# The 257th key's probabilities and values held in 128-row tiles, 96 rows of them zero, in both cross-attentions

## The chip, the cores and the metric

The kernel runs on one NeuronCore of a Trainium2 chip. The metric is the device time of one execution in microseconds (us), lower is better. TensorE (PE in the profile) does the matrix products; VectorE (DVE), ScalarE (ACT) and GpSimd (POOL) do the elementwise work; SyncE (SP) issues most of the DMA transfers. Each engine runs its own instructions in order and waits on semaphores that the others raise.

## The reference, cut to what matters

The program is two layers of a Perceiver over 32 batches of 32 tokens, width 512. Each layer adds a cross-attention over 257 context rows, a self-attention and a feed-forward part. The two cross-attentions are what the change touches:

```python
# layer 0: 16 heads of 32, keys and queries L2-normalised
attn = softmax(einsum('bhqd,bhkd->bhqk', q, k) + attn_bias)      # 257 keys
oup  = einsum('bhqk,bhkd->bhqd', attn, v)                         # then @ Wo + bo
# layer 1: one head of 512, masked
attn = softmax(where(mask == 0, -inf, Q @ K.T / sqrt(512)))       # 257 keys
out  = (attn @ V) @ Wo.T + bo
```

257 keys are two tiles of 128 and one key left over. The rest (a causal linear attention, a top-2-of-8 mixture of experts, a causal self-attention, a feed-forward layer with a 4-bit rounding) is not touched.

## The kernel before, in words

The program is four phases, one after the other, with a barrier between them.

Phase A (tiles named `pa_`) does layer 0 up to the routing; phase B (`pb_`) the experts; phase C (`pc_`) layer 1's cross-attention and self-attention; phase D (`pd_`) the last feed-forward layer. The 1024 tokens are 8 tiles of 128 rows, and a tile holds 4 batches.

In phase A a loop runs over the 8 tiles. Each iteration has 20 slots (`SLOTS`), a fixed software pipeline: in slot k an engine does its share of several things at once, in the order in which the function `iteration` writes them. On TensorE a slot k holds, in this order:

- `scores(i, k)` (L339): one product 128x257 of unit k. A unit is one batch of the tile with 4 heads, so a tile has 16 units (`UNITS`).
- `probs_transposed(i, k-2)` (L348, L349, L350): the normalised probabilities `pn` of a unit are turned, two tiles of 128 keys and then the tail. The tail is one key; DVE spreads it with a one-hot row over 32 columns (one for each batch of the whole input), so that the turned tail `pTtail` has 32 rows, of which the row of the own batch holds the probabilities and 31 are zero.
- `values(i, k-3)` (L360, L361, L362): the products of values and probabilities, three that are accumulated in the same PSUM columns: keys 0 to 127, keys 128 to 255, and the tail. The tail's product (L362) has the 32 rows of `vtail` (the 257th value row of every batch) as its left side and the 32 rows of `pTtail` as its right.
- one step of the previous tile's `chain` (output projection, linear attention, routing), one of the next tile's `queries` (L327, L367, L426), one key half's `keys_transposed` (L317) and one `projected` half (L60, L61, L62: keys or values of the next tile, twelve products 128x512 in fp32r).

ACT copies the turned probabilities out of PSUM (`probs_copy`, L507 and L508) and does the exponentials; DVE adds the bias and takes the maximum (L698) and scales the probabilities (L705, L707, L709). The products of L339, L348 to L350, L360 to L362 are in fp32, and the trace shows each fp32 product as two TensorE passes, so that 128 calls of L362 are x256.

The operand order of a product is `matmul(out, left, right)`; the left side is loaded as weights (LDWEIGHTS, PEld in the profile), the right side streams. The profile writes the shape of the loaded side as rows*columns: 128*128 is the full array, 32*128 has 32 rows (a sum over 32), 128*32 has 32 columns.

In phase C two tiles of tokens run side by side (r = 0 and 1), 4 pairs in all. In stage "o" (L1646, L1649) a tile's output starts with the tail, `pTtail` (32 rows) against `ctx_tail` (the 257th context row of each batch, 32x512), and then 8 products with 32 columns, four of them at a time beside each other in the array.

The constants are loaded by SP at the start of a phase. DVE clears some tiles with memsets at the start of phases A and C, and raises `init` for those that others wait for: PE, ACT, POOL and DVE itself wait for 4 in phase A, POOL for 2 in phase C.

Of the kernel before, what the change touches and what calls it, by code (L numbers as in the profile page):

```python
# [11 lines left out]
ACT = mybir.ActivationFunctionType  # L12
AX = mybir.AxisListType

P = 128
B, LQ, LK, D = 32, 32, 257, 512
T = B * LQ
TILES = T // P
# [11 lines left out]
KH = 2  # L30
# [70 lines left out]
def phase_a(nc, A, X, XN3T, chosen, slot_of, xs_dram, xs_out):  # L101
    with ExitStack() as ctx:
        sb = lambda n, s, d=F32: ctx.enter_context(nc.sbuf_tensor("pa_" + n, s, d))
# [9 lines left out]
        ctx_tail = sb("ctx_tail", [P, C, B])  # L113
        keysT = [sb(f"keysT{j}", [P, C, LK]) for j in range(BT)]
        vals = [[sb(f"vals{j}_{h}", [P, D]) for h in range(KH)] for j in range(BT)]
        vtail = sb("vtail", [B, D])
        ktailT = sb("ktailT", [P, C, B])
        kraw = [sb(f"kraw{r}", [P, D]) for r in range(2)]
        ksq = [sb(f"ksq{r}", [P, D]) for r in range(2)]
# [17 lines left out]
        rsum = [sb(f"rsum{r}", [P, 1]) for r in range(2)]  # L137
        pn = [sb(f"pn{r}", [P, KH * P + B]) for r in range(2)]
        pT = [sb(f"pT{r}", [P, KH * P]) for r in range(2)]
        pTtail = [sb(f"pTtail{r}", [B, P]) for r in range(2)]  # L140
        onehot = sb("onehot", [P, B, B])
        bq = sb("bq", [P, D])
        bo = sb("bo", [P, D])
# [118 lines left out]
        with nc.Block() as block:  # L262
# [36 lines left out]
            def _(pe):  # L299
# [109 lines left out]
                def queries(i, k):  # L409

                    if k == AT["xT1"]:
                        if isinstance(i, int) and i == -1:
                            pe.wait_ge(w_in, 16 * len(consts))
                            pe.wait_ge(init, 4)
                        pe.wait_ge(xn_ready, norms(i, 1) + 1)
                        turn(i, "xT1", xn)
                    if k == AT["q"]:
                        project(i, "q", [xnT1[:, c, :] for c in range(C)], [wq[:, c, :] for c in range(C)])
                    if k == AT["qT"]:
                        pe.wait_ge(qhat_ready, i + 2)  # L420
                        turn(i, "qT", qs)
# [42 lines left out]
            def _(act):  # L464
# [38 lines left out]
                def probs_copy(i, u):  # L503
                    m, r = UNITS * i + u, u % 2
                    act.wait_ge(pt_full, m + 1)
                    act.wait_ge(pv_done, turn_before(m, u))
                    act.activation(pT[r][:], pt_ps[:, 0:KH * P], ACT.Copy).then_inc(pt_copied, 1)  # L507
                    act.activation(pTtail[r][:], pt_ps[0:B, KH * P:KH * P + P], ACT.Copy).then_inc(pt_tail, 1)  # L508

                def iteration(i, own, nxt, past):  # L510
                    for k in range(SLOTS):
# [28 lines left out]
                    act.wait_ge(wkv_in[m], 16)  # L540
                    act.activation(w[0][:], w_raw[m], ACT.Copy).then_inc(w_hi, 1)

                act.wait_ge(init, 4)
                act.activation(qscale[:], qscale[:], ACT.Exp).then_inc(scale_ready, 1)
                iterations(act, iteration)

# [1 line left out]
            def _(pool):  # L548
# [63 lines left out]
                            scatter(i)  # L612

                pool.sem_inc(xn3_stored, 1)
                pool.wait_ge(init, 4)
                iterations(pool, iteration)

            @block.vector
            def _(dve):
# [214 lines left out]
                def tail_norm():  # L834

                    dve.wait_ge(tail_n2, 1)
                    norm2_of(qsq[0:B, :], qn2[0:B, :]).then_inc(tail_n2, 1)
                    dve.wait_ge(tail_inv, 1)
                    dve.tensor_tensor(heads(qs[0:B, :]), heads(s_ps[0][0:B, :]), spread(qinv[0:B, :], B), ALU.mult)\
                       .then_inc(tail_hat, 1)  # L840
                    step(dve.tensor_copy(vtail[:], s_ps[1][0:B, :]))

                def iteration(i, own, nxt, past):
                    step.restart()
# [21 lines left out]
                            norm2(half[0], half[1], half[3])  # L866

                dve.memset(qblock[:], 0.0).then_inc(init, 1)
                step(dve.memset(eps[:], 1e-5))
                dve.memset(mhalf[:], -0.5).then_inc(init, 1)  # L870
                step(dve.memset(chosen[:], 0.0))
# [4 lines left out]
                    dve.tensor_tensor(lo[:], w_raw[m], cast(hi[:]), ALU.subtract).then_inc(w_lo, 1)  # L876
                dve.wait_ge(c_in, 16 * len(first_consts))
                dve.tensor_scalar(qscale[:], qscale[:], float(np.log(100.0)), None, ALU.min).then_inc(init, 1)
                dve.wait_ge(init, 4)
                dve.wait_ge(scale_ready, 1)  # L880
                iterations(dve, iteration)

# [572 lines left out]
def phase_c(nc, A, X, XN3T, prefetch):  # L1455
    with ExitStack() as ctx:
# [16 lines left out]
        av_b = sb("av_b", [HK, 1])  # L1473
        causal = sb("causal", [P, P])
        own_batch = sb("own_batch", [P, TILES, B])
        ctx_tail = sb("ctx_tail", [B, D])
        ctxT = two("ctxT", [P, BT, C, LK])
        keys = two("keys", [P, BT, KH, D])
        mask = two("mask", [P, LK], I32)
# [6 lines left out]
        prob = two("prob", [P, LK]) + [sb(f"prob{r}", [P, P]) for r in (2, 3)]  # L1486
        nmax, total, inv = four("nmax", [P, 1]), four("total", [P, 1]), four("inv", [P, 1])
        pn = two("pn", [P, KH * P + B]) + [sb(f"pn{r}", [P, P]) for r in (2, 3)]
        pT, pTtail = two("pT", [P, KH * P]) + [sb(f"pT{r}", [P, P]) for r in (2, 3)], two("pTtail", [B, P])
        o, oT = two("o", [P, D]), two("oT", [P, C, P])  # L1490
        qk, va = late("qk", [HK, 2, P]), late("va", [P, HK])
        zT = late("zT", [HK, P])
# [27 lines left out]
        def iterations(eng, body):  # L1520

            body(0, own=True, past=False)
            with eng.Fori(1, PAIRS) as i:
                body(i, own=True, past=True)
            body(PAIRS, own=False, past=True)

        def each(stage, i, own, past):
            for name in STAGES:
                if name in OF_SELF:
                    if past:  # L1530
                        for r in (2, 3):
                            stage(name, i - 1, r)
                elif own:
                    for r in (0, 1):
                        stage(name, i, r)

        with nc.Block() as block:
# [154 lines left out]
            @block.scalar  # L1692
            def _(act):
                def stage(name, i, r):
                    ps = bank[r]
                    if name == "s":
                        act.wait_ge(l_ready[r], i + 1)
                        act.activation(prob[r][:], logit[r][:], ACT.Exp, bias=nmax[r][:],
                                       accum_out=total[r][:]).then_inc(p_ready[r], 1)
                    if name == "pT":  # L1700
                        act.wait_ge(full[r], turn(i, name) + 1)
                        act.activation(pT[r][:], ps[:, 0:KH * P], ACT.Copy)
                        act.activation(pTtail[r][:], ps[0:B, KH * P:KH * P + P], ACT.Copy).then_inc(freed[r], 1)
                    if name == "o":
                        act.wait_ge(full[r], turn(i, name) + 1)
                        act.activation(o[r][:], ps[:], ACT.Copy).then_inc(freed[r], 1)
                    if name == "s2":
                        act.wait_ge(l_ready[r], i + 1)
                        act.activation(prob[r][:, 0:P], logit[r][:, 0:P], ACT.Exp, bias=nmax[r][:],
                                       accum_out=total[r][:]).then_inc(p_ready[r], 1)  # L1710
                    if name == "pT2":
                        act.wait_ge(full[r], turn(i, name) + 1)
                        act.activation(pT[r][:, 0:P], ps[:, 0:P], ACT.Copy).then_inc(freed[r], 1)

                iterations(act, lambda i, own, past: each(stage, i, own, past))

            @block.gpsimd
# [28 lines left out]
            def _(dve):  # L1746
# [107 lines left out]
                    dve.sem_inc(freed[r], 1)  # L1854
                dve.memset(eps[:], 1e-5).then_inc(init, 1)
                dve.memset(mhalf[:], -0.5).then_inc(init, 1)
                dve.wait_ge(w_first, 16 * len(first_consts))
                for dst, b in ((bq_wide, bq), (bv_wide, bv)):
                    dve.tensor_copy(dst[:], per_chunk(b)).then_inc(wide, 1)
# [421 lines left out]
def laid_out(np_, x):  # L2281
# [29 lines left out]
        "ffn_w": c_(np_.stack([x["L1_ffn_w_gate"].reshape(FC, P, D), x["L1_ffn_w_up"].reshape(FC, P, D),  # L2311
                               x["L1_ffn_w_down"].reshape(C, P, FC, P).transpose(2, 1, 0, 3).reshape(FC, P, D)], 1)
                     .reshape(FFN_TILES, P, D)),
        "ctx": ctx, "ctx_tail_rows": c_(ctx[:, LK - 1]), "mask": x["mask_BxSxS2_ik0"].reshape(TILES, P, LK),
        "l1_wq": rows(x["L1_xattn_Wq"]), "l1_wk": rows(x["L1_xattn_Wk"]), "l1_wv": rows(x["L1_xattn_Wv"]),
        "l1_wo": cols(x["L1_xattn_Wo"]), "l1_bq": tall(x["L1_xattn_bq"]), "l1_bk": tall(x["L1_xattn_bk"]),
        "l1_bv": tall(x["L1_xattn_bv"]), "l1_bo": wide(x["L1_xattn_bo"]),
# [55 lines left out]
```

## Time and profile before

| | |
|---|---|
| median of 3 runs | 1870.66 us (1864.69 to 1872.14) |
| the profiled execution's own time | 1867.37 us |
| its span, first to last instruction | 1865.6 us |
| mean granted TensorE clock | 0.927 of full |
| PE busy | 1643.7 us (88%) |
| DVE busy | 1166.6 us (63%) |
| ACT busy | 594.3 us (32%) |
| POOL busy | 569.9 us (31%) |
| DMA over the span | 106 GB/s mean |

Busy time is the time in which an engine had at least one instruction under way. Matmuls are pipelined and the profile models their ends, so the duration of one matmul says less than the distance from its start to the next one's start. Phase A ends near 790 us, phase B near 1312 us and phase C near 1567 us of the span. The chain that ended last was followed back by the profile only through phase D.

### The profile page before, as it was taken

What the parts mean: (1) busy time and instruction counts of PE and PEld (TensorE: products, weight loads), DVE (VectorE), ACT (ScalarE), POOL (GpSimd) and SP (SyncE); (2) the same over time, 40 slices, a digit from 0 to 9 for tenths busy, and PEclk for the clock granted to TensorE, in tenths of its full rate; (3) what the DMA queues carried; (4) which work ended last, traced back from release to release, by engine and by line L of the source; (5) the groups of instructions that cost most, each with busy time, mean ns of one, the idle gap of its engine ahead of it and who ended that gap; (6) DMA issues with size and microseconds to landing.
All of it is one profiled execution on the core that took longest, in us unless ns stands there. A gap on an engine that the chain in (4) does not pass through costs nothing. (4 is left out here: it accounts for less than half of the span.)

```text
span 1865.6 us, 25430 instructions
## 1 busy us (share of the span) xinstructions
PE 1643.7 (88%) x8562; PEld 1300.2 (70%) x8562; DVE 1166.6 (63%) x2602; ACT 594.3 (32%) x1276; POOL 569.9 (31%) x417
## 2 busy tenths in 40 slices
PE   6999999999999999839888999994698885588987
PEld 2777777777777777627677888883455553587876
DVE  2445565656565656748887999994233455377772
ACT  2434343444334343312223556561000001412121
POOL 2644343534344444021111222124000001623242
PEclk9989999999999999959999999997698897699998
DMA  5220102020201010023323787883814450400000
GB/s 213 79 80 22 70 24 80 23 79 22 71 31 69 32 67 12 11 89 130 122 93 133 282 305 278 310 278 107 317 67 179 150 198 18 135 7 6 11 6 17
DMA packets 74655, 196.86 MB, mean 106 GB/s; under 512 B 7088, under 2 KB 26544, under 8 KB 67152
## 3 DMA queue, kind: packets, MB, share of 16 engines
q1 hardware_dynamic: 62512, 170.15, 25.5%
q10 hardware_dynamic: 9504, 17.31, 2.8%
q0 software_dynamic: 2560, 8.39, 1.4%
q8 instruction: 45, 0.74, 0.2%
q14 instruction: 34, 0.28, 0.0%
HBM read 173.02 MB, written 39.58 MB: 114 GB/s over the span
## 5 line engine op out<-in xcount | busy, mean ns | idle before, releaser
L560 POOL TENSOR_TENSOR pa_kinv<-pa_kn,pa_mhalf 128x16 f32<-128x16 f32 x64 | 186.3, 2910 | 270.9 <-DVE pa_kn L631 270.5
L698 DVE CUSTOM_DVE_ANT_0 pa_logit<-pa,pa_bias 128x257 f32<-128x257 f32 x128 | 54.0, 423 | 147.4 <-issue 146.4
L1282 POOL TENSOR_TENSOR pb_hid_lo<-pb_gated,pb_hid_hi 128x256 fp32r<-128x256 f32 x60 | 69.0, 1164 | 216.1 <-ACT pb_hid_hi L1246 215.5
L60 PE MATMUL pb<-pb_xn_hi,pb_w_lo 128*128 128x256 f32 (+1 forms) x368 | 121.7, 331 | 9.7 <-DVE pb_w_lo L1312 9.7
L1312 DVE TENSOR_TENSOR pb_w_lo<-pb_raw,pb_w_hi 128x2048 fp32r<-128x2048 f32 x51 | 124.0, 2434 | 8.4 <-ACT pb_w_hi L1192 8.4
L60 PE MATMUL pd<-pd_wgu_hi,pd_xT_lo 128*128 128x352 f32 x256 | 91.6, 358 | 36.2 <-DVE pd_xT_lo L2205 13.6
L500 ACT ACTIVATE pa_prob<-pa_logit,pa_nmax 128x257 f32<-128x257 f32 x128 | 65.4, 511 | 182.2 <-DVE pa_nmax L698 182.0
L61 PE MATMUL pb<-pb_xn_lo,pb_w_hi 128*128 128x256 f32 (+1 forms) x368 | 120.3, 327 | 0.0
L62 PE MATMUL pb<-pb_xn_hi,pb_w_hi 128*128 128x256 f32 (+1 forms) x368 | 119.9, 326 | 0.0
L1192 ACT ACTIVATE pb_w_hi<-pb_raw 128x2048 fp32r<-128x2048 f32 x51 | 97.5, 1916 | 58.0 <-PE pb L62 42.9
L60 PE MATMUL pa<-pa_wk_hi,pa_ctx_lo 128*128 128x512 f32 x256 | 109.5, 428 | 0.0
L60 PE MATMUL pa<-pa_wv_hi,pa_ctx_lo 128*128 128x512 f32 x256 | 107.3, 419 | 0.0
L62 PE MATMUL pa<-pa_wk_hi,pa_ctx_hi 128*128 128x512 f32 x256 | 101.4, 396 | 0.0
L62 PE MATMUL pa<-pa_wv_hi,pa_ctx_hi 128*128 128x512 f32 x256 | 101.2, 395 | 0.0
L61 PE MATMUL pa<-pa_wk_lo,pa_ctx_hi 128*128 128x512 f32 x256 | 100.8, 394 | 0.0
L61 PE MATMUL pa<-pa_wv_lo,pa_ctx_hi 128*128 128x512 f32 x256 | 100.4, 392 | 0.0
L477 ACT ACTIVATE pa_ksq<-pa 128x512 f32<-128x512 f32 x64 | 38.2, 597 | 166.2 <-PE pa L62 166.2
L61 PE MATMUL pd<-pd_wgu_lo,pd_xT_hi 128*128 128x352 f32 x256 | 89.6, 350 | 0.0
L62 PE MATMUL pd<-pd_wgu_hi,pd_xT_hi 128*128 128x352 f32 x256 | 89.6, 350 | 0.0
L554 POOL TENSOR_TENSOR pa_ctx_lo<-pa_ctx_raw,pa_ctx_hi 128x1024 fp32r<-128x1024 f32 x32 | 77.2, 2411 | 23.8 <-ACT pa_ctx_hi L470 23.8
L60 PEld LDWEIGHTS pb<-pb_xn_hi,pb_w_lo 128*128 128x128 f32 x368 | 71.7, 195 | 15.6 <-issue 9.8
L60 PEld LDWEIGHTS pd<-pd_wgu_hi,pd_xT_lo 128*128 128x128 f32 x256 | 54.1, 211 | 39.2 <-issue 32.5
(373 smaller groups left out, 4361.7 us busy)
## 6 DMA issues: line engine op xcount, KB each, us to landing
pb_raw<-experts SPq DMA_DIRECT2D x51, 1024.0 KB, 6.0
pc_ctxT<-ctxT SPq DMA_DIRECT2D x8, 2056.0 KB, 11.7
pa_ctx_raw<-ctxT SPq DMA_DIRECT2D x32, 512.0 KB, 4.0
pc_keys<-ctx SPq DMA_DIRECT2D x32, 512.0 KB, 12.7
pb_q_raw<-ffn_w ACTq DMA_DIRECT2D x33, 256.0 KB, 2.8
quantised<-pb_q_turn ACTq DMA_DIRECT2D x33, 256.0 KB, 2.5
XN3T<-expert_rows SPq DMA_DIRECT2D x15, 512.0 KB, 6.4
XN3T<-b SPq DMA_DIRECT2D x15, 512.0 KB, 5.2
```

The costliest lines, as they stand in the source:

```text
L60: pe.matmul(out, ll, rh, start=start, stop=False)
L61: pe.matmul(out, lh, rl, start=False, stop=False)
L62: return pe.matmul(out, lh, rh, start=False, stop=stop)
L477: act.activation(ksq[h][:], k_ps[:], ACT.Square).then_inc(k_sq, 1)
L500: act.activation(prob[r][:], logit[r][:], ACT.Exp, bias=nmax[r][:], scale=-1.0, accum_out=psum_[r][:]).then_inc(p_ready, 1)
L554: pool.tensor_tensor(ctx_lo[j % 2][:], ctx_raw[j % 2][:], cast(ctx_hi[j % 2][:]), ALU.subtract)\
L560: pool.tensor_tensor(dst, src, mhalf[0:src.shape[0], :], ALU.pow).then_inc(done, 1)
L698: dve.tensor_tensor_reduce(logit[r][:], s_ps[r][:, 0:LK], bias[:], -1.0, 3e38, ALU.add, ALU.min, nmax[r][:]).then_inc(l_ready, 1)
L1192: act.activation(w[m][0][:], raw[m][:], ACT.Copy).then_inc(w_hi[m], 1)
L1282: pool.tensor_tensor(hT[1][:, o, :], h[:, o, :], cast(hT[0][:, o, :]), ALU.subtract).then_inc(hid_lo, 1)
L1312: dve.tensor_tensor(w[m][1][:], raw[m][:], cast(w[m][0][:]), ALU.subtract).then_inc(w_lo[m], 1)
```

## The change

Both tails get tiles of 128 rows. In phase A `vtail` becomes 128x512 and `pTtail` 128x128; DVE clears them once at the start (three memsets), and afterwards only rows 0 to 31 are written, by the same instructions as before. In phase C `pTtail` becomes 128x128, cleared once by two memsets, and `ctx_tail` 128x512, whose 96 further rows come as zeros from the host's array. L362 and L1646 thereby sum over 128 rows, 96 of which add zero. `init` is raised more often, and the waits for it are adapted; ACT gets a wait for it in phase C.

```diff
-        vtail = sb("vtail", [B, D])
+        vtail = sb("vtail", [P, D])
...
-        pTtail = [sb(f"pTtail{r}", [B, P]) for r in range(2)]
+        pTtail = [sb(f"pTtail{r}", [P, P]) for r in range(2)]
...
-                            pe.wait_ge(init, 4)
+                            pe.wait_ge(init, 6)
...
-                    act.activation(pTtail[r][:], pt_ps[0:B, KH * P:KH * P + P], ACT.Copy).then_inc(pt_tail, 1)
+                    act.activation(pTtail[r][0:B, :], pt_ps[0:B, KH * P:KH * P + P], ACT.Copy).then_inc(pt_tail, 1)
...
-                    step(dve.tensor_copy(vtail[:], s_ps[1][0:B, :]))
+                    step(dve.tensor_copy(vtail[0:B, :], s_ps[1][0:B, :]))
...
                 dve.memset(qblock[:], 0.0).then_inc(init, 1)
+                step(dve.memset(vtail[:], 0.0))
+                for r in range(2):
+                    dve.memset(pTtail[r][:], 0.0).then_inc(init, 1)
                 step(dve.memset(eps[:], 1e-5))
...
-        ctx_tail = sb("ctx_tail", [B, D])
+        ctx_tail = sb("ctx_tail", [P, D])
...
-        pT, pTtail = two("pT", [P, KH * P]) + [sb(f"pT{r}", [P, P]) for r in (2, 3)], two("pTtail", [B, P])
+        pT, pTtail = two("pT", [P, KH * P]) + [sb(f"pT{r}", [P, P]) for r in (2, 3)], two("pTtail", [P, P])
...
-                        act.activation(pTtail[r][:], ps[0:B, KH * P:KH * P + P], ACT.Copy).then_inc(freed[r], 1)
+                        act.activation(pTtail[r][0:B, :], ps[0:B, KH * P:KH * P + P], ACT.Copy).then_inc(freed[r], 1)
...
+                act.wait_ge(init, 4)
                 iterations(act, lambda i, own, past: each(stage, i, own, past))
...
                 dve.memset(mhalf[:], -0.5).then_inc(init, 1)
+                for r in range(2):
+                    dve.memset(pTtail[r][:], 0.0).then_inc(init, 1)
...
-        "ctx": ctx, "ctx_tail_rows": c_(ctx[:, LK - 1]), "mask": ...
+        "ctx": ctx, "ctx_tail_rows": np_.concatenate([ctx[:, LK - 1], np_.zeros((P - B, D), np_.float32)], 0), "mask": ...
```

No instruction of TensorE, ACT, POOL or SP changes its place; only shapes change there. On DVE memsets come in at the start of phase A, ahead of the splits of the weights (`pa_wk_lo`, `pa_wv_lo`):

```order
 L868 MEMSET pa_qblock 128x2048
-L869 MEMSET pa_eps 128x1
-L870 MEMSET pa_mhalf 128x16
-L871 MEMSET chosen 128x8
-L872 MEMSET pa_ones 128x128
-L876 TENSOR_TENSOR pa_wk_lo<-XN3T,pa_wk_hi 128x2048
+L869 MEMSET pa_vtail 128x512
+L871 MEMSET pa_pTtail 128x128 x2
+L872 MEMSET pa_eps 128x1
+L873 MEMSET pa_mhalf 128x16
+L874 MEMSET chosen 128x8
+L875 MEMSET pa_ones 128x128
+L879 TENSOR_TENSOR pa_wk_lo<-XN3T,pa_wk_hi 128x2048
```

Three memsets stand between `pa_qblock` and `pa_eps`; all that followed follows in the same order.

## Rows read from the trace of the kernel before

**Rows 1.** Windows: length, busy PE, PEld, DVE, ACT, POOL; clock; DMA share; GB/s
```profile
172.00:260.00 88.00, 86.06 (x441) 67.49 (x440) 50.25 (x172) 36.66 (x101) 36.18 (x22) 0.98 0.15 49
1420.00:1560.00 140.00, 123.51 (x734) 71.39 (x733) 65.80 (x168) 13.38 (x46) 7.64 (x20) 0.87 0.36 135
```

**Rows 2.** Waits of PE in 172 to 790 us: total, times, longest
```profile
PE pa L348 <- DVE pa_pn L709: 11.0, 6, 1.9
```

**Rows 3.** Timeline of PE from 300 us: start, duration, engine, line, op
```profile
300.52 0.27 PE L350 MATMUL pa<-pa_ident,pa_pn 128*32 128x128 f32 x1
300.63 0.39 PE L360 MATMUL pa<-pa_pT,pa_vals 128*128 128x128 f32 x2
300.86 0.39 PE L361 MATMUL pa<-pa_pT,pa_vals 128*128 128x128 f32 x2
301.17 0.48 PE L362 MATMUL pa<-pa_pTtail,pa_vtail 32*128 32x128 f32 x2
301.58 1.09 PE L382 MATMUL pa<-pa_xnT,pa_aq 128*64 128x128 f32 x8
```

**Rows 4.** Timeline of PE from 313 us, a product with 64 rows
```profile
313.93 0.48 PE L388 MATMUL pa<-pa_qk 64*128 64x128 f32 x2
314.34 0.50 PE L60 MATMUL pa<-pa_wv_hi,pa_ctx_lo 128*128 128x512 f32 x1
```

**Rows 5.** Timeline of PE from 355 us, a projection behind a tail
```profile
355.06 0.50 PE L60 MATMUL pa<-pa_wv_hi,pa_ctx_lo 128*128 128x512 f32 x1
355.40 0.40 PE L61 MATMUL pa<-pa_wv_lo,pa_ctx_hi 128*128 128x512 f32 x1
355.64 0.39 PE L62 MATMUL pa<-pa_wv_hi,pa_ctx_hi 128*128 128x512 f32 x1
```

**Rows 6.** Timeline of PE from 362 us, an iteration's opening
```profile
362.99 3.59 PE L367 MATMUL pa<-pa_wo,pa_oT 128*128 128x512 f32 x8
366.42 0.60 PE L317 MATMUL pa<-pa_ident,pa_khat 128*128 128x128 f32 x4
```

**Rows 7.** Timeline from 346 us: probabilities ready on DVE, turned on PE
```profile
348.40 0.35 DVE L709 TENSOR_SCALAR pa_pn<-pa_prob,pa_rsum 128x256 f32<-128x256 f32 x1
...
353.79 0.27 PE L348 MATMUL pa<-pa_ident,pa_pn 128*128 128x128 f32 x1
```

**Rows 8.** Timeline from 740 us, the last tile
```profile
750.12 0.66 PE L327 MATMUL pa<-pa_ident,pa_xn 128*128 128x128 f32 x4
...
750.61 0.60 PE L339 MATMUL pa<-pa_keysT,pa_qblock 128*128 128x257 f32 x2
751.05 0.27 PE L348 MATMUL pa<-pa_ident,pa_pn 128*128 128x128 f32 x1
...
752.73 0.25 ACT L508 ACTIVATE pa_pTtail<-pa 32x128 f32<-32x128 f32 x1
...
753.12 0.30 PE L348 MATMUL pa<-pa_ident,pa_pn 128*128 128x128 f32 x1
```

**Rows 9.** Timeline of PE in phase C, stage "o", full and half clock
```profile
1385.96 1.12 PE L1646 MATMUL pc<-pc_ctx_tail,pc_pTtail 32*128 32x512 f32 x2 [0.29 <-ACT pc_pTtail L1703]
1387.02 1.92 PE L1649 MATMUL pc<-pc_keys,pc_pT 128*32 128x512 f32 x16
...
1430.85 2.07 PE L1646 MATMUL pc<-pc_ctx_tail,pc_pTtail 32*128 32x512 f32 x2
1432.85 3.64 PE L1649 MATMUL pc<-pc_keys,pc_pT 128*32 128x512 f32 x16
```

**Rows 10.** Timeline of DVE near the start
```profile
3.28 0.17 DVE L872 MEMSET pa_ones<- 128x128 f32 x1
8.20 2.29 DVE L876 TENSOR_TENSOR pa_wk_lo<-XN3T,pa_wk_hi 128x2048 fp32r<-128x2048 f32 x1 [4.75 <-ACT pa_wk_hi L541]
```

**Rows 11.** Window of phase C (columns of Rows 1)
```profile
1360.00:1370.00 10.00, 10.00 (x106) 6.89 (x105) 4.39 (x14) 1.20 (x4) 0.00 (x0) 1.00 0.01 2
```

**Rows 12.** Tile pa_pn: ns min/median/max of one, first and last start
```profile
L707 DVE TENSOR_SCALAR pa_pn<-pa_onehot,pa_prob,pa_rsum x128: 299/300/2179, 87.5 to 781.8; 128x32 f32 x80, 128x32 f32<-128x32 f32 x48
```

More of the change, by code:

```diff
@@ L541, in _ @@
                     act.activation(w[0][:], w_raw[m], ACT.Copy).then_inc(w_hi, 1)
-                act.wait_ge(init, 4)
+                act.wait_ge(init, 6)
                 act.activation(qscale[:], qscale[:], ACT.Exp).then_inc(scale_ready, 1)
@@ L614, in _ @@
                 pool.sem_inc(xn3_stored, 1)
-                pool.wait_ge(init, 4)
+                pool.wait_ge(init, 6)
                 iterations(pool, iteration)
@@ L878, in _ @@
                 dve.tensor_scalar(qscale[:], qscale[:], float(np.log(100.0)), None, ALU.min).then_inc(init, 1)
-                dve.wait_ge(init, 4)
+                dve.wait_ge(init, 6)
                 dve.wait_ge(scale_ready, 1)
@@ L2313, in laid_out @@
                      .reshape(FFN_TILES, P, D)),
-        "ctx": ctx, "ctx_tail_rows": c_(ctx[:, LK - 1]), "mask": x["mask_BxSxS2_ik0"].reshape(TILES, P, LK),
+        "ctx": ctx, "ctx_tail_rows": np_.concatenate([ctx[:, LK - 1], np_.zeros((P - B, D), np_.float32)], 0), "mask": x["mask_BxSxS2_ik0"].reshape(TILES, P, LK),
         "l1_wq": rows(x["L1_xattn_Wq"]), "l1_wk": rows(x["L1_xattn_Wk"]), "l1_wv": rows(x["L1_xattn_Wv"]),
```

## The prediction

> **What bounds the kernel now.** I read the windows first, since the share of busy time over the whole span mixes four phases. In a steady iteration of phase A, 88 us long, TensorE has work under way for 86.06 us, DVE for 50.25, ACT for 36.66 and POOL for 36.18, at a granted clock of 0.98 (the 2.4 GHz level nearly throughout) [rows 1]. So phase A is bound by TensorE, and what is taken from TensorE's stream there shortens it, as long as the others keep up. The waits of TensorE say where they don't: over 618 us it waits 11.0 us in 6 places for the probabilities of L709, once in an iteration [rows 2]. That is the iteration's opening, behind the 3.43 us of the output projection (L367, 362.99 to 366.42 [rows 6]), on whose result DVE's normalisation and logits wait. Everywhere else the reader should look for distance between "ready" and "used": the probabilities scaled at 348.40 to 348.75 are turned at 353.79, 5.0 us later [rows 7]. Of the stretch 1420 to 1560 us of phase C TensorE is busy for 123.5 of 140 us, at a clock of 0.87 [rows 1]: mostly TensorE, not wholly.
>
> Last, the timeline of TensorE, pass by pass. I read distances from start to start, not durations, because ends are modelled and passes overlap. This is where the change is priced.
>
> **The 32-row product in phase A.** L350 to L360 is 0.11 us for one pass. Six passes (L360, L361, L362, two each) at that pace would take 0.66 us. From the start of L360 (300.63) to the start of what follows L362 (301.58) it is 0.95 us [rows 3]. The extra 0.29 us stands at the 32-row product: L361's pair goes on for 0.31 us instead of 0.22 before L362 starts (entry, 0.09), and L362's pair for 0.41 instead of 0.22 (0.19: half between its two passes, half at the exit). The columns, operand type and PSUM bank are those of L360 and L361; what differs is the number of rows. A second witness: L388, with 64 rows, also takes 0.41 us for its pair before the next starts [rows 4]. So I read the loss as one of a part-height product, at three places: going in, between its two passes, coming out. With 128 rows L362 should look like L361.
>
> Something more hangs on the product behind it, which starts slowly as well. Four transposes behind L362 take 0.49 us (750.12 to 750.61 [rows 8]) instead of 4 x 0.11 = 0.44: 0.05. A projection's first pass takes 0.34 us to its second, which then takes 0.24 to the third [rows 5]: 0.10.
>
> Counts from the program's order: 8 tiles x 16 units = 128 calls. Behind the tail come transposes 45 times, a product of 256 columns or more with 128 rows 39 times, another 128-row product 28 times, a 64-row product 14 times (L388 and the linear attention's output); two units at the edges I leave out. Sum:
> - 128 x 0.29 = 37.1 us for entry, second pass and exit;
> - less 14 x 0.09 = 1.3 us, where the change from 128 to 64 rows is still paid at the exit;
> - behind it 45 x 0.05 + 39 x 0.10 + 28 x 0.03 = 7.0 us (0.03 is my middle between 0 and the 0.05 of the transposes).
> That is 42.8 us of TensorE's time.
>
> What of it reaches the end? In the openings nothing is lost: between the output projection, from which the wait hangs, and the turned probabilities of unit 1 no tail product runs, so the waits of 11.0 us neither shrink nor grow. In steady slots a tail's 0.33 us comes off a distance of some microseconds [rows 7]. The last tile is different. It has no next tile's projections between its units, and a unit takes 2.07 us (L348 at 751.05 and 753.12); the second of these starts 0.14 us behind the end of ACT's copy (L508, 752.73 + 0.25 [rows 8]). There the latency through ACT sets the pace for part of the units. I take half of its 16 x 0.33 = 5.3 us as lost: 2.7. Phase A: 40.1 us.
>
> Bounds. No trace of before shows the padded L362. From above, the nearest row is L361 with the same columns, which the sum uses; if the units at half clock count double (the first at about 90 us) it is 2 us more. From below: if the 32-row form were not the cause, nothing is gained; a loss would need the padded product to be slower than 0.41 us a pair, for which no 128x128 row stands. I take the value of L361.
>
> **Phase C.** L1646's two passes of 512 columns take 1.06 us at full clock (1385.96 to 1387.02) and 2.00 at half (1430.85 to 1432.85) [rows 9]. The plain 128-row pass of 512 columns is 3.43 / 8 = 0.43 us [rows 6], so a pair is 0.86, or 1.72 at half clock. Gain 0.20 or 0.28, and an entry of 0.09 or 0.16 (the phase A price, once and nearly twice). Eight calls, three at full and five at half clock: 3 x 0.29 + 5 x 0.44 = 3.1 us. By the 88% that TensorE is busy there I count 2.5. Bounds 0 and 3.1.
>
> **What the change adds.** Memsets on DVE: six times the 0.17 us of the 128x128 one, 1.0 us, in front of the rest. DVE stands idle for 4.75 us before the first weight split, waiting for ACT [rows 10]; without that cover they cost 1.0. In phase C two of them, 0.3 us, lie before the first weights arrive, where TensorE had nothing either. The tail's constant grows by 192 KB. From 1360 to 1370 us TensorE is 10.00 of 10 us busy while DMA is at 0.01 [rows 11]: the constants were in before they were asked for, so this costs nothing. ACT's new wait comes long after the memsets. ACT's copies keep their shapes. Zero.
>
> **Sum.** 40.1 + 2.5 = 42.6 us less than the profiled execution's 1867.4 (span 1865.6): 1824.8. The median shown is 3.3 us above that execution, so what is measured lies between 1825 and 1828; I say 1826.
>
> **Two rules weighed.** The rows say that a pair with 32 rows takes 0.41 us and one with 128 rows 0.22 [rows 3]. The Trainium skill, "TensorE: Matmul & The Clock Gate", section "Why this matters for your kernels", says that a single product with K=32 takes the same time as one with K=128. By that rule padding brings nothing; it is the first rival below, and the trace does not agree. The skill's "TensorEngine Tiling (Array Packing)", section "Key Properties", says that changing the tiling mode drains the engine. Entry and exit of L362 agree, the 32-column product only in part: from L350, 128 rows by 32 columns, to L360 it is 0.11 us, no drain. By the rule taken for columns as well the transposes would go on paying, which changes nothing in the sum.
>
> **Rivals.**
> - *Nothing is gained: 1867.* If the 0.29 us belonged to the third product of an accumulation, or to its operand's late copy, padding would leave it. For it: L362 is always the last of three. Against it: L388 shows the same 0.41 with 64 rows and no accumulation. Chance 0.04.
> - *The others set the pace sooner: 1846.* If DVE, ACT or POOL were within 0.3 us in half of the slots, half of 42.6, or 21, would be lost. For it: the last tile looks like that, and the openings' wait. Against it: 50.25 of 88 us busy and 5.0 us of distance. Chance 0.14.
> - *Slower: 1880.* L707 takes 300 ns in the median and 2179 at most [rows 12]. My reading is that POOL's split of the context, running at the same time, stretches it by 1.9 us. With shorter slots DVE's instructions meet POOL's otherwise. There are 32 splits (4 for each tile), and I count 7 meetings as there already, one for each opening. If the other 25 stretched one each, with nothing between it and TensorE, and L707's own 0.3 us were waited for again, that is 25 x 2.2 = 55 us against 42.6 gained: 1880. It decides from 20 further meetings on the path. Against it: those meetings are in slots with microseconds of distance. Chance 0.02.
> - My forecast: 0.80.
>
> **How the numbers follow.** This kernel can be told from no change at about 0.5%, 9 us. The forecast and the half-gain case are faster by more: 0.94; of the first rival all is "same", 0.04; slower 0.02. Range: the forecast's own error is about 8 us (runs of before spread over 7.5 us, the followers' 7.0 us, phase C's 2.5 and the last tile's 2.7 may each fall out otherwise): 1817 to 1835. To leave no more than 2 in 10 out I go up to the half-gain case: 1817 to 1845.
>
> **What would show it.** In the profile after: L362 as 128*128; from L361 to L362 0.22 us for the pair instead of 0.31; from L362 to its follower 0.22 to 0.23; an iteration of phase A about 82.5 to 83 us instead of 88; the first product of phase B some 40 us earlier; the openings' waits still about 1.8 us each. If pairs stay at 0.41, the cause was not the rows. If they fall and the iteration does not, the wait lines of PE will name who is late. If phase B or D changes its length, that is none of this change's doing.

## The result, and the profile after

The changed kernel takes 1811.5 us in the median of 4 runs (1810.3 to 1816.0), the kernel before 1867.7 us of 4 (1859.0 to 1872.1). The ratio is 0.971, with a 95% interval of 0.968 to 0.974. On a second occasion, against 23 runs of before, the same kernels gave 1811.6 and 1867.7 us, ratio 0.971 (0.968 to 0.974). The change is worth 54 us by the ratio and 56 by the medians; the sum of the prediction had 42.6. The forecast of 1826 us was 14.5 us too high, and 1811.5 lies below the range of 1817 to 1845.

First the place that the sum was made for, the timeline of TensorE in phase A of the changed kernel (start, duration, engine, line, op, shape of the loaded side):

```profile
283.76 0.39 PE L360 MATMUL pa<-pa_pT,pa_vals 128*128 128x128 f32 x2
283.98 0.39 PE L361 MATMUL pa<-pa_pT,pa_vals 128*128 128x128 f32 x2
284.21 0.39 PE L362 MATMUL pa<-pa_pTtail,pa_vtail 128*128 128x128 f32 x2
284.52 1.09 PE L382 MATMUL pa<-pa_xnT,pa_aq 128*64 128x128 f32 x8
...
291.39 0.39 PE L362 MATMUL pa<-pa_pTtail,pa_vtail 128*128 128x128 f32 x2
291.62 0.60 PE L317 MATMUL pa<-pa_ident,pa_khat 128*128 128x128 f32 x4
```

L361's pair now takes 0.23 us to L362, where it took 0.31 [rows 3]; L362's pair 0.23 us to L317. In front of a product with 64 columns (L382) it takes 0.31 us: a price at the exit stays. So it does in front of one with 64 rows:

```profile
295.81 0.39 PE L361 MATMUL pa<-pa_pT,pa_vals 128*128 128x128 f32 x2
296.03 0.39 PE L362 MATMUL pa<-pa_pTtail,pa_vtail 128*128 128x128 f32 x2
296.35 0.48 PE L388 MATMUL pa<-pa_qk 64*128 64x128 f32 x2
296.77 0.53 PE L60 MATMUL pa<-pa_wv_hi,pa_ctx_lo 128*128 128x512 f32 x1
297.12 0.40 PE L61 MATMUL pa<-pa_wv_lo,pa_ctx_hi 128*128 128x512 f32 x1
```

The windows of the changed kernel (length, busy PE, PEld, DVE, ACT, POOL, granted clock, DMA share, GB/s) answer to [rows 1]:

```profile
16.00:776.50 760.50, 724.09 (x3843) 574.37 (x3842) 451.75 (x1548) 304.41 (x825) 332.61 (x207) 0.98 0.15 54
92.00:104.00 12.00, 11.57 (x60) 10.04 (x61) 6.56 (x26) 5.20 (x16) 1.76 (x3) 0.86 0.15 45
...
1280.00:1517.00 237.00, 215.60 (x1295) 134.71 (x1296) 103.19 (x259) 20.17 (x65) 12.15 (x32) 0.91 0.44 167
1383.00:1397.00 14.00, 12.85 (x57) 4.46 (x57) 4.93 (x18) 3.46 (x12) 0.98 (x4) 0.76 0.31 113
```

The same places in the kernel before:

```profile
15.30:819.80 804.50, 770.43 (x3844) 593.65 (x3844) 452.47 (x1549) 305.04 (x826) 332.96 (x207) 0.97 0.15 51
92.00:104.00 12.00, 11.53 (x38) 9.04 (x39) 4.14 (x20) 2.79 (x10) 0.74 (x2) 0.57 0.14 45
...
1322.40:1568.70 246.30, 225.12 (x1296) 137.54 (x1296) 103.36 (x259) 18.88 (x64) 12.15 (x32) 0.87 0.43 159
1427.00:1441.00 14.00, 12.40 (x43) 3.19 (x44) 2.61 (x11) 2.86 (x11) 0.00 (x0) 0.52 0.19 57
```

Read the first row of each: phase A, from its first to its last matmul, went from 804.5 to 760.5 us (761.1 without the rounding of the window). The last of these matmuls, the routing's, starts at 819.8 us; the 790 us given for phase A's end ahead of the prediction are the end of the last tile's units. The third: phase C from 246.3 to 237 us. Phases B (452 us) and D (279 us) and the gaps between the phases are the same to 1 us. So the profiled executions differ by 43 us in phase A and 9 in phase C; the changed kernel's profiled run, 1816.0 us, is the slowest of its four, hence 51 there and 54 to 56 in the medians.

The second and fourth rows show what the prediction had taken as given: the granted clock. At about 92 to 104 us (the first units of phase A) it went from 0.57 to 0.86, and at the output stage of a pair in phase C from 0.52 to 0.76, with TensorE about as busy as before.

The waits of TensorE in the steady iterations (total, times, longest):

```profile
PE pa L348 <- DVE pa_pn L709: 11.0, 6, 1.9
PE pa L348 <- ACT pa_pTtail L508: 3.3, 6, 1.4
```

The openings' wait is the same as in [rows 2], as foreseen. That for ACT's copy grew by 2 us.

### The profile page after: what moved, and what is told of

The parts are those of the page before. It is cut to its first block and busy times, and to the rows that moved or that the text cites. A ratio compares the mean times of both kernels' runs of the same rounds, so it can differ in the third digit from the quotient of the medians.

```text
span 1814.2 us, 25436 instructions
## 1 busy us (share of the span) xinstructions
PE 1586.8 (87%) x8562; PEld 1276.9 (70%) x8562; DVE 1167.5 (64%) x2607; ACT 594.2 (33%) x1276; POOL 568.8 (31%) x417
## 5 line engine op out<-in xcount | busy, mean ns | idle before, releaser
L560 POOL TENSOR_TENSOR pa_kinv<-pa_kn,pa_mhalf 128x16 f32<-128x16 f32 x64 | 186.5, 2914 | 240.8 <-DVE pa_kn L631 240.5
L1285 POOL TENSOR_TENSOR pb_hid_lo<-pb_gated,pb_hid_hi 128x256 fp32r<-128x256 f32 x60 | 69.1, 1165 | 216.0 <-ACT pb_hid_hi L1249 215.5
L60 PE MATMUL pb<-pb_xn_hi,pb_w_lo 128*128 128x256 f32 (+1 forms) x368 | 120.3, 327 | 9.7 <-DVE pb_w_lo L1315 9.7
L60 PE MATMUL pd<-pd_wgu_hi,pd_xT_lo 128*128 128x352 f32 x256 | 91.8, 359 | 35.8 <-DVE pd_xT_lo L2211 13.6
L61 PE MATMUL pb<-pb_xn_lo,pb_w_hi 128*128 128x256 f32 (+1 forms) x368 | 119.0, 323 | 0.0
L60 PE MATMUL pa<-pa_wk_hi,pa_ctx_lo 128*128 128x512 f32 x256 | 108.3, 423 | 0.0
L60 PE MATMUL pa<-pa_wv_hi,pa_ctx_lo 128*128 128x512 f32 x256 | 106.9, 418 | 0.0
L61 PE MATMUL pa<-pa_wv_lo,pa_ctx_hi 128*128 128x512 f32 x256 | 100.8, 394 | 0.0
L61 PE MATMUL pa<-pa_wk_lo,pa_ctx_hi 128*128 128x512 f32 x256 | 99.9, 390 | 0.0
L61 PE MATMUL pd<-pd_wgu_lo,pd_xT_hi 128*128 128x352 f32 x256 | 89.8, 351 | 0.0
L60 PEld LDWEIGHTS pb<-pb_xn_hi,pb_w_lo 128*128 128x128 f32 x368 | 70.9, 193 | 15.3 <-issue 9.8
L60 PEld LDWEIGHTS pd<-pd_wgu_hi,pd_xT_lo 128*128 128x128 f32 x256 | 54.1, 211 | 38.9 <-issue 32.1
```

The lines of the kernel that those rows point to most:

```text
L60: pe.matmul(out, ll, rh, start=start, stop=False)
L61: pe.matmul(out, lh, rl, start=False, stop=False)
L560: pool.tensor_tensor(dst, src, mhalf[0:src.shape[0], :], ALU.pow).then_inc(done, 1)
L1285: pool.tensor_tensor(hT[1][:, o, :], h[:, o, :], cast(hT[0][:, o, :]), ALU.subtract).then_inc(hid_lo, 1)
```

## The experiments

Two theories stood against each other. *Price*: the change is worth what the part-height products cost on TensorE at a given clock; the rest of the 54 us is chance. *Clock*: part-height products also keep TensorE longer at its lower level of 1.2 GHz, and padding gives that back. To tell them apart I use one number for each phase: the time from its first to its last matmul, and within it the time at the lower level (granted clock 0.5), summed from the trace's clock records. A bound TensorE loses half of that time, so length minus half of it is the phase at equal clock. TensorE isn't bound in the closing of phase A, where every trace has 22 to 28 us at 0.5; that shifts the rows nearly alike (kernels with the same phase A agree within 1.5 us). Phase C's column at equal clock is itself the test there: it stays within 214.7 to 215.9 us in every kernel that does all the work.

| kernel | A | at 0.5 | A, equal clock | C | at 0.5 | C, equal clock |
|---|---|---|---|---|---|---|
| before, first profile | 804.5 | 47.7 | 780.6 | 246.3 | 62.0 | 215.3 |
| before_look1 | 805.6 | 49.0 | 781.1 | 243.9 | 56.2 | 215.8 |
| before_look2 | 805.5 | 49.0 | 781.0 | 243.4 | 55.6 | 215.6 |
| c_only | 796.5 | 31.8 | 780.6 | 238.7 | 47.6 | 214.9 |
| a_only | 757.5 | 30.7 | 742.2 | 245.9 | 61.6 | 215.1 |
| changed, first profile | 761.1 | 35.4 | 743.4 | 237.2 | 42.6 | 215.9 |
| after_again | 757.0 | 28.8 | 742.6 | 236.5 | 42.0 | 215.5 |
| tail64 | 801.6 | 45.5 | 778.9 | 243.9 | 56.1 | 215.9 |
| tail_twice | 784.2 | 28.8 | 769.8 | 237.3 | 42.8 | 215.9 |
| c_last32 | 761.1 | 35.3 | 743.5 | 240.5 | 49.3 | 215.9 |
| c_last128 | 757.4 | 28.8 | 743.0 | 239.7 | 48.6 | 215.4 |
| c_none | 754.5 | 23.8 | 742.6 | 235.9 | 51.6 | 210.1 |
| rows128 | 754.7 | 34.1 | 737.7 | 241.5 | 53.7 | 214.7 |
| rows_a | 757.1 | 41.0 | 736.6 | 236.8 | 42.3 | 215.7 |

**The change again (after_again)**, no edit.

> The changed kernel against the kernel before, on one chip, in 5 rounds. If the 51 us by which the two profiled executions differ are the change's doing, the ratio is 0.972 (1867 to 1815), give or take 0.002. If some 10 us of it were the luck of one execution, it is 0.977 (42.6 us, the sum of my forecast).

Measured: 1811.6 us, ratio 0.971 (0.968 to 0.974), as by the first alternative (0.972), not the second (0.977). The 54 us are not the luck of one execution.

**Phase A alone (a_only).**

```diff
-        ctx_tail = sb("ctx_tail", [P, D])
+        ctx_tail = sb("ctx_tail", [B, D])
...
-        pT, pTtail = ..., two("pTtail", [P, P])
+        pT, pTtail = ..., two("pTtail", [B, P])
```

> Padded tail in phase A alone, phase C as before. Theory of the sum (the part-height product costs its own 0.29 us and what follows it): phase A 43 us shorter, the time 43 us below the kernel before, phase C as long as before (246 us from its first to its last matmul) with half-clock stretches of 13.65 us around its 32-row products. Rival (the clock in phase C depends only on where the phase lies in time, which has now moved by 43 us): phase C 237 us as in the changed kernel, and the time about 50 us below.

Measured: 1819.1 us, ratio 0.973 (0.971 to 0.976): 49 us, 6 more than the theory had. Phase A is 47 us shorter, 38 at equal clock; the rest is its clock. Phase C 245.9 us, and its output stage as before:

```profile
1276.00:1522.00 246.00, 225.11 (x1296) 137.54 (x1296) 103.50 (x259) 18.88 (x64) 12.16 (x32) 0.87 0.43 159
1381.00:1395.00 14.00, 12.85 (x43) 3.21 (x44) 2.22 (x9) 2.94 (x12) 0.00 (x0) 0.52 0.24 79
```

So phase C's clock does not depend on where the phase lies in time: 46 us earlier it is as low as before. The rival falls.

**Phase C alone (c_only)**, the other half of the diff.

> Padded tail in phase C alone, phase A as before. Theory (32-row products of 512 columns keep TensorE at the 1.2 GHz level for longer): phase C about 237 us instead of 246, half-clock stretches at the output stage 6.8 us instead of 13.7, the time 9 us below the kernel before. Rival (only the direct price of 3 us; the rest of phase C's gain was chance): phase C 243 us, the time 3 us below.

Measured: 1855.7 us, ratio 0.995 (0.993 to 0.997), 9 us by the ratio and 12 by the medians. Its 12 executions lie at 1852 to 1856 us (seven) and at 1863 to 1867 (five); the profiled one, 1855.0, is of the lower group, with 31.8 us at 0.5 in a phase A that nothing had changed. Phase C alone, 238.7 against 243.4 to 246.3 us, is 5 to 8 us shorter.

```profile
1317.00:1556.00 239.00, 217.77 (x1295) 136.51 (x1296) 103.30 (x259) 20.16 (x65) 12.15 (x32) 0.90 0.44 164
1422.00:1436.00 14.00, 12.80 (x58) 4.46 (x57) 5.00 (x19) 3.45 (x12) 0.93 (x3) 0.76 0.32 104
```

The clock theory's stretches of 6.8 us, and its phase C to 2 us. In the table, C at equal clock is 215 to 216 us with and without padding: all that phase C gains is the clock, and its direct price is nil.

**64 rows (tail64).**

```diff
-        vtail = sb("vtail", [P, D])
+        vtail = sb("vtail", [HK, D])
```

and the same for `pTtail` and `ctx_tail` (HK is 64).

> Both tails in tiles of 64 rows. Theory (any product of part height pays at entry, between its passes and at exit): L362's pair to its follower 0.41 us as with 32 rows, phase A 804 us, the time within 5 us of the kernel before; if the low clock in phase C goes with the number of rows, it may come down by part of the 9 us. Rival (the price depends on how many rows are left out): a distance between 0.22 and 0.41 us, and a time between the two kernels.

Measured: 1862.3 us, ratio 0.997 (0.995 to 0.999). Its timeline:

```profile
305.00 0.39 PE L361 MATMUL pa<-pa_pT,pa_vals 128*128 128x128 f32 x2
305.31 0.48 PE L362 MATMUL pa<-pa_pTtail,pa_vtail 64*128 64x128 f32 x2
305.73 0.66 PE L317 MATMUL pa<-pa_ident,pa_khat 128*128 128x128 f32 x4
```

0.31 and 0.42 us, as with 32 rows. The price does not depend on how many rows are missing. Phase A is 801.6 us, 2 less at equal clock than before, and the time 5 us below the kernel before. Here L362 and L388 have the same height, and stand behind each other:

```profile
309.98 0.39 PE L361 MATMUL pa<-pa_pT,pa_vals 128*128 128x128 f32 x2
310.30 0.48 PE L362 MATMUL pa<-pa_pTtail,pa_vtail 64*128 64x128 f32 x2
310.62 0.38 PE L388 MATMUL pa<-pa_qk 64*128 64x128 f32 x2
310.94 0.53 PE L60 MATMUL pa<-pa_wv_hi,pa_ctx_lo 128*128 128x512 f32 x1
311.30 0.40 PE L61 MATMUL pa<-pa_wv_lo,pa_ctx_hi 128*128 128x512 f32 x1
```

The same place in the kernel before, with 32 and then 64 rows (the two lines between are [rows 4]):

```profile
313.20 0.39 PE L361 MATMUL pa<-pa_pT,pa_vals 128*128 128x128 f32 x2
313.51 0.48 PE L362 MATMUL pa<-pa_pTtail,pa_vtail 32*128 32x128 f32 x2
...
314.68 0.39 PE L61 MATMUL pa<-pa_wv_lo,pa_ctx_hi 128*128 128x512 f32 x1
```

Count the changes of height from the start of L361 to the start of L61. Before has three (128 to 32, to 64, to 128) and takes 1.48 us. This trace has two and takes 1.32; the changed kernel has two as well (128, 128, 64, 128) and takes 1.31 (295.81 to 297.12). With both products at 128 rows (rows_a, below: 292.22 to 293.12) there is none, and it is 0.90. So a change of height costs 0.19 to 0.21 us, and a product of part height costs nothing of its own: behind one of its own height L388's second pass starts 0.11 us behind its first, as in a full product, and behind another height 0.21 us. What looked like a slow second pass is the second half of the price of entry. In phase C the output stage is at 0.52 again.

**How much of TensorE's time reaches the end (tail_twice).**

```diff
-                    pe.matmul(out, vtail[:, fs], pTtail[u % 2][:], start=False, stop=True).then_inc(pv_done, 1)
+                    pe.matmul(out, vtail[:, fs], pTtail[u % 2][:], start=False, stop=False)
+                    pe.matmul(out, vtail[:, fs], pTtail[u % 2][:], start=False, stop=True).then_inc(pv_done, 1)
```

> The changed kernel with phase A's tail product issued twice (the tail is counted twice in the sum, so the output is another one). It measures how much of TensorE's time in phase A reaches the end. Theory (TensorE bounds every slot but the openings): 128 more pairs of 0.22 us, phase A 28 us longer than in the changed kernel (785 to 789 us), the time 1840. Rival (DVE, ACT or POOL set the pace in half of the slots): 14 us, the time 1826.

Measured: 1841.1 us, ratio 0.985 (0.982 to 0.987) against the kernel before, 29.6 us more than the changed kernel's 1811.5. Phase A at equal clock is 27 us longer (769.8 against 742.6) for 128 pairs of 0.22 us, 28 us. The rival that the other engines set the pace in half of the slots (the prediction's 1846) is refuted: nearly all of TensorE's time in phase A counts, even after the change.

**Where the tail stands in phase C (c_last32, c_last128).** Phase A is padded in both; the tail of phase C comes behind the 8 products of 32 columns, with 32 and with 128 rows.

```diff
-                        pe.matmul(ps[:], pTtail[r][:], ctx_tail[:], start=True, stop=False, skip_group_check=True)
                         for h in range(KH): ...
+                        mm = pe.matmul(ps[:], pTtail[r][:], ctx_tail[:], start=False, stop=True, skip_group_check=True)
```

> Phase A padded; in phase C the tail has 32 rows as before, but is added behind the 8 products of 32 columns instead of ahead of them. Theory (32-row products at the output stage keep the clock at 1.2 GHz, wherever they stand in it): half-clock stretches of 13.7 us in the middle pairs, phase C 245 us. Rival (what counts is that the first matmuls of the stage have full height): stretches of 6.8 us, phase C 238 us.

> The changed kernel with phase C's padded tail behind the 8 products of 32 columns. With the 32-row tail in that place phase C was 240.5 us. Theory (rows and place both matter): stretches of 6.8 us at most and phase C 236 to 238 us. Rival (a stage that opens with products of 32 columns holds the clock down by itself): 240 us or more, with a stretch of 10 us or longer.

Measured, one run each: phase C 240.5 and 239.7 us. The windows of the second output stage, c_last32 first:

```profile
1383.00:1397.00 14.00, 12.85 (x57) 4.52 (x57) 4.69 (x18) 3.46 (x12) 0.76 (x3) 0.76 0.28 104
```

```profile
1379.00:1393.00 14.00, 12.83 (x57) 4.47 (x57) 4.75 (x18) 3.46 (x12) 0.81 (x3) 0.76 0.31 105
```

Both have 0.76. My theory that 32-row products hold the clock down wherever they stand was wrong: behind the others they don't, in the two middle pairs (in the last pair of c_last32 the stretch was 10 us). The theory of c_last128 had its stretches right and the phase 2 us too short. Its rival, that a stage which opens with products of 32 columns holds the clock down, is wrong too: with the tail last and 128 rows high the output stages have stretches of 6.8, 6.8 and 6.8 us, the changed kernel's. Both phases have 6 to 7 us more at 0.5 than its 42.6. In c_last128 they lie behind the output stages: the stretch behind the last pair is 6.8 us instead of 3.4, and the phase's end has 3.9 instead of 1.1. In c_last32 half of them lie in the last pair (10.2 instead of 6.8), the rest at the end (4.7).

So look at the two middle pairs. Their stretches are 13.7 us in the five traces with a part-height product ahead of the rest (the kernel before three times, a_only, tail64), and 6.8 us in all nine others: full height ahead, none, or the tail behind at either height. Where the phase lies in time doesn't sort them: it starts at 1276 to 1325 us in the first group and at 1273 to 1317 in the second. In these pairs a part-height product ahead of the rest, while the clock is down, keeps it down for longer; that is shown, how it does so is not.

The trace of c_last128 also says what the padded product pays in this stage. Once it stands between a product of 32 columns and a full one:

```profile
1341.79 1.13 PE L1654 MATMUL pc<-pc_ctx_tail,pc_pTtail 128*128 128x512 f32 x2
1342.76 0.60 PE L1575 MATMUL pc<-pc_ident,pc_o 128*128 128x128 f32 x4
```

That is 0.97 us, where it is 1.05 with products of 32 columns on both sides: a switch on one side only.

**No tail in phase C (c_none)**, the tail's product taken out, the 257th key missing from layer 1's cross-attention, so that the output is another one.

> The changed kernel without phase C's tail product (the 257th key is left out of layer 1's cross-attention, so the output is another one). Theory (the 32-row products held the clock down; the padded ones cost their columns alone): stretches of 6.8 us as in the changed kernel, phase C 7 to 10 us shorter than its 237 us (8 pairs of 0.86 us, some at half clock). Rival (the padded product is what lifts the clock, by filling the array for 2 us): without it the stretches are 13.7 us again and phase C is 237 to 240 us.

Measured, one run: stretches of 6.8 us, clock 0.76 in the output stages, and 5 to 6 us less at equal clock. Phase C as a whole is only 1.3 us shorter (235.9), because 9 us more of it were at 0.5: 5.5 in its opening, 3.5 at its end. The padded product doesn't lift the clock by being there; the 32-row one, ahead of the rest, keeps it down.

**The other part-height products (rows128, rows_a).** Phase A's `qk`, `numT` and `ao` on 128 rows (rows_a), and phase C's `qk`, `zT` and `ao` as well (rows128).

```diff
-        qk = sb("qk", [HK, 2 * P])
+        qk = sb("qk", [P, 2 * P])
...
-        numT = sb("numT", [HK, P])
+        numT = sb("numT", [P, P])
```

> The changed kernel with the products of 64 rows (L388 and the output of the linear attention in phase A, the scores and the output of the self-attention in phase C) on tiles of 128 rows too, 64 of them zero. Theory (any part-height product pays 0.3 to 0.4 us): in phase A 16 of them, 5 us; in phase C 16 of them, 5 us at full clock and more if the clock comes back sooner; together 8 to 12 us, the time 1800 to 1804. Rival (in phase C they are in chains of waits and the gain there is hidden): 5 us, 1807.

> The changed kernel with the 64-row products of phase A alone (L388 and the linear attention's output) on 128 rows, phase C as in the changed kernel. Theory (phase A saves 5 us at equal clock, as the trace with all of them padded shows, and that kernel lost it again to the clock in phases B and C): phase C 237 us, the time 1806 to 1808. Rival (what is gained in phase A is given back as half-clock time later whatever phase C does): 1811 or more.

Measured: rows128 1819.1 us, ratio 0.973 (0.970 to 0.975), no better than the changed kernel and 15 us above what the theory had at most. rows_a 1811.1 us, ratio 0.970 (0.967 to 0.972), as the rival had it. The timeline of rows_a shows that the products did become cheaper: L388's pair takes 0.15 us to the next start, where [rows 4] has 0.41.

```profile
292.22 0.39 PE L361 MATMUL pa<-pa_pT,pa_vals 128*128 128x128 f32 x2
292.44 0.39 PE L362 MATMUL pa<-pa_pTtail,pa_vtail 128*128 128x128 f32 x2
292.66 0.39 PE L388 MATMUL pa<-pa_qk 128*128 128x128 f32 x2
292.81 0.47 PE L60 MATMUL pa<-pa_wv_hi,pa_ctx_lo 128*128 128x512 f32 x1
293.12 0.40 PE L61 MATMUL pa<-pa_wv_lo,pa_ctx_hi 128*128 128x512 f32 x1
```

The 0.15 us is less than a full pair's 0.22, since L60 starts early here and then takes 0.31 to L61. Read the two together: 0.46 us, where the kernel before takes 0.75 (313.93 to 314.68).

At equal clock phase A is 5 to 7 us shorter, as expected (737.7 and 736.6 against 742.6 to 743.4). Phase C of rows128 gained hardly 1 us of the expected 5 (214.7). And the time at 0.5 grew: rows_a has 41.0 us at 0.5 in phase A instead of 28.8 to 35.4. rows128 has 53.7 us in phase C instead of 42, and its phase B, untouched, is 4 us longer at 0.95 where the changed kernel's has 0.97. Whether that is chance or the edits' doing is not settled; no version here beats the changed kernel.

**The kernel before, twice more (before_look1, before_look2).**

> The kernel before, unchanged, profiled once more. It shows how much of phase A's and phase C's low clock is the luck of one execution. Theory (phase C's long stretches come with its 32-row products, phase A's stretches are chance): two stretches of 13.7 us in phase C's middle pairs and phase C 244 to 247 us, as in the first profile; phase A anywhere from 796 to 805 us. Rival (phase C's are chance too): stretches of 6.8 us and phase C below 240 us.

> The same as the run before it, a third profile of the kernel before: phase C 244 to 247 us with stretches of 13.7 us by the theory, below 240 us by the rival; phase A from 796 to 805 us.

Measured: 1867.6 and 1868.0 us; phase C 243.9 and 243.4 us, clock at the output stage 0.53 and 0.54. Phase A 805.6 and 805.5. The long stretches of phase C came back in both, so they are not chance. Phase A scatters less than I had thought: three profiles of before have 20 us at 0.5 between 80 and 740 us, the first stretch of 10.2 us at 93 us in each; c_only's, with the same phase A, has 7 us. The padded ones (a_only, the changed kernel twice, both c_last) have 3 to 7 us, and their stretch at 92 us is 3.4 us long. The other traces are less clear: 14 us in tail64, but 10 in rows128 and 15 in rows_a, both padded.

## Why the prediction was wrong, step by step

**Direction and place: right.** Phase A was bound by TensorE, the 32-row product cost time at three distances, and 128 rows took that away. The 0.29 us of each unit held within 0.02 us in front of full products: the three pairs take 0.67 us in front of a transpose now (L360 starts at 290.95, L317 at 291.62), 0.28 less than the 0.95 of before. In front of L382, where [rows 3] was read, they take 0.76 (283.76 to 284.52), and only 0.19 was gained. What the distances were of, the prediction had half wrong: not a second pass that runs slowly because of its height, but a change of height, which costs some 0.2 us going in and as much coming out, part of that in the next product (tail64, above). The sum is the same for a single product between full ones.

**Phase A, 40.1 us: right within 2 us at equal clock.** The table gives 38 (780.6 to 781.1 against 742.2 to 743.4). The 14 tails in front of products with 64 columns gave less than the sum had: the exit of 0.31 us to L382 stayed, a switch from 128 to 64 columns. At 0.09 us each it is the same 1.3 us that the sum takes off for 64 rows. I had priced columns as free from L350, a transpose, and it is an exception. The last tile was read well: TensorE's work in it fell by 4.3 us, the tile by 2, so that half was lost, as in the sum. The windows over it, before and then after:

```profile
743.00:789.00 46.00, 42.08 (x250) 31.93 (x249) 35.35 (x153) 18.18 (x68) 3.43 (x6) 1.00 0.00 1
```

```profile
701.00:745.00 44.00, 37.74 (x250) 30.03 (x248) 35.12 (x153) 18.36 (x68) 4.13 (x6) 1.00 0.01 4
```

**The failed step: the clock was taken as given.** In phase C I priced eight calls, "three at full and five at half clock", as if the calls would stay at the level where they had been. The trace of before showed the low clock just at those calls: [rows 9] has 2.00 us where 1.06 stood earlier, and [rows 1] 0.87. I made a factor of it, and no rival. In the changed kernel (where the tail is L1649 and the 32-column products are L1652) a middle pair's first call is still at the lower level, the second no longer:

```profile
1385.70 1.92 PE L1649 MATMUL pc<-pc_ctx_tail,pc_pTtail 128*128 128x512 f32 x2
1387.54 2.97 PE L1652 MATMUL pc<-pc_keys,pc_pT 128*32 128x512 f32 x16
1390.44 1.12 PE L1649 MATMUL pc<-pc_ctx_tail,pc_pTtail 128*128 128x512 f32 x2
1391.49 1.92 PE L1652 MATMUL pc<-pc_keys,pc_pT 128*32 128x512 f32 x16
```

The second call of a middle pair in the kernel before:

```profile
1436.42 2.07 PE L1646 MATMUL pc<-pc_ctx_tail,pc_pTtail 32*128 32x512 f32 x2
1438.42 3.24 PE L1649 MATMUL pc<-pc_keys,pc_pT 128*32 128x512 f32 x16
1441.59 0.65 PE L1683 MATMUL pc<-pc_pT,pc_va 128*64 128x128 f32 x4
```

Everything in the stage, not the tail alone, gains from that: the second 16 passes took 3.2 us before and take 1.9. Phase C's term of 2.5 us measured 6 to 10 as clock, 8 in the middle. And the direct 0.20 us for each call was wrong in itself: at full clock the padded pair still takes 1.05 us (1390.44 to 1391.49) instead of 1.06, because it stands between products of 32 columns and pays for that switch (0.97 with the switch on one side, in c_last128). I had taken 0.86 from products that stand among their like. Had the clock stayed, phase C would have gained next to nothing.

In phase A the same thing is worth some 8 us: half of the 17 us by which the three profiles of before lie above the padded ones at the lower level (48.6 against 29 to 35 in the whole phase, 20 against 3 to 7 in the loop). It is seen as a difference between kernels in 3 and 5 traces; c_only's trace, with before's phase A at 7 us, and rows_a's, padded and at 15, say that chance has a part in it. That padding causes this term is therefore not shown, as it is for phase C.

Together: 38 (A, equal clock) + 8 (A, clock) + 8 (C, clock) = 54 us, against 40.1 + 2.5.

**The two rules.** That a product with K=32 costs what one with K=128 costs (the Trainium skill, "TensorE: Matmul & The Clock Gate", "Why this matters for your kernels") does not hold here for a product between others of full height: 0.41 against 0.23 us a pair. What costs is the change of height, and in tail64 the product behind another of its own height pays none. That changing the tiling mode drains the engine (the Trainium skill, "TensorEngine Tiling (Array Packing)", "Key Properties") agrees with the traces for rows, 0.19 to 0.21 us for each change, and better than I had granted also for columns: 0.31 us to L382, 1.05 us in the middle of phase C's stage. Only the turned tail (L350) does not pay.

**What the change adds: right.** DVE's idle time before the first weight split fell from 4.75 to 3.85 us, and the split starts at 8.24 us instead of 8.20:

```profile
3.06 0.48 DVE L869 MEMSET pa_vtail<- 128x512 f32 x1
3.64 0.31 DVE L871 MEMSET pa_pTtail<- 128x128 f32 x2
...
8.24 2.29 DVE L879 TENSOR_TENSOR pa_wk_lo<-XN3T,pa_wk_hi 128x2048 fp32r<-128x2048 f32 x1 [3.85 <-ACT pa_wk_hi L541]
```

**Rivals and range.** None of the three rivals came: not nothing, not half (tail_twice), not slower (L707 still takes 301 ns in the median and 2176 at most, and the openings' waits are 11.0 us as before). The range reached 19 us up, for losses, and 9 us down. Its lower end had no mechanism in it. An iteration was also not 88 us, as the prediction put it from a window of that length, but 94 to 95, and is 89 now; the sum did not use it.

## What to carry to other kernels

- A matmul whose contraction is shorter than 128 rows, between full ones, pays for two changes of height, here 0.28 us on top of its 0.22, and 0.05 to 0.10 more in the product behind it. If the missing rows can be zeros that are written once, pad it; where it can't be, put products of the same height behind each other. Price it from start to start, with the same neighbours, and count the product behind it in.
- Where the granted clock in a stretch is below 1, the clock is a term of its own: say which way the edit moves it, and widen the range on that side. What TensorE runs right after a fall can change how long it stays down.
- Compare at equal clock before saying what an edit did, and look where in the phase the time at the lower level lies. Two further edits here took 5 to 7 us out of phase A at equal clock and gave no time; the time at the lower level was longer.

## What the runs showed of the hardware that I had not expected

- TensorE was as busy at either level: 12.40 of 14 us busy at a granted clock of 0.52 with the 32-row tail, 12.85 of 14 at 0.76 with the padded one, and 12.85 at 0.52 in a_only. The busy share does not tell the levels apart. The clock fell at the same place in all of them, behind the self-attention's scores, where TensorE waits 0.4 to 1.1 us at a time for DVE.
- A part-height product costs the same with 32 and with 64 rows (0.31 us in, 0.42 out). The price belongs to the change of height, 0.19 to 0.21 us each: two products of 64 rows behind each other pay for two changes together, not for four, and 32 rows next to 64 pay for three.
- Which property of the first products after a fall brings the clock back sooner (rows, distance between passes, or the drains) stays open. Over the whole of phase C the lower level lasts 42 to 48 us with the padded tail ahead (54 in rows128), 49 with the tail last at either height, 52 without it and 56 to 62 with a part-height tail ahead, and the last pair of before recovered after 6.8 us with its 32-row tail in front.
